# Two attention and expert layers: x loaded in five pieces, own semaphores for the maxima, first expert weights split earlier, new instruction orders

### What does this kernel compute?

```python
x = x + jnp.tanh(g_xattn[0]) * _L0_xattn_ref(_layernorm(x), ctx_1024, ctx_1024, ...)
x = x + jnp.tanh(g_ffn[0]) * _L0_ffn_ref(_layernorm(x), L0_ffn_gate_w, ...)       # gelu
x = x + jnp.tanh(g_xattn[1]) * _L1_xattn_ref(_layernorm(x), ctx_1024, mask, ...)
x = x + jnp.tanh(g_ffn[1]) * _L1_ffn_ref(_layernorm(x), L1_ffn_router_w, ...)     # relu, capacity
# x, ctx_1024: (8, 256, 256) float32; expert weights 8 (layer 1: 7) x 256 x 1024 and back
```

### What was edited?

Attention: x comes in five transfers instead of two, interleaved with weights and context. Each of the four transfers of a batch's maxima has its own semaphore, and scores wait for their own one. The two copies of the queries on GpSimd become two steps with a semaphore each. Of the first normalised batches VectorE keeps one and GpSimd does the second. The step lists of all five queues are reordered, and the number of fillers changes (first batches: 62 before, 86 after; last batches: 42 before, 77 after, in each layer). Experts: the first weights (w1) of blocks 0 and 1 are split before anything else, an activation whose result nobody reads loads ScalarE's Gelu table early, block 1's inputs are turned after the first pair of products of block 0, and the last block's output is finished and scattered in two halves.

```diff
-        x_ld = [sem("x_ld0"), sem("x_ld1")]
+        x_ld = [sem(f"x_ld{i}") for i in range(XP)]          # XP = 5
-        m_ld = sem("m_ld")
+        m_ld = [sem(f"m_ld{c}") for c in range(CH)]
-        FIRST, LAST = 2, 2
+        FIRST, LAST = 1, 1
...
-            sp.dma_start(x[:, 0:QT, :], src[:, 0:QT, :]).then_inc(x_ld[0], 16)
...
-            sp.dma_start(x[:, QT:TT, :], src[:, QT:TT, :]).then_inc(x_ld[1], 16)
+            def load_x(i):
+                tiles = slice(i * QT, i * QT + QT) if i < XP - 1 else slice(i * QT, TT)
+                sp.dma_start(x[:, tiles, :], src[:, tiles, :]).then_inc(x_ld[i], 16)
...
@@ scores
                 if c == 0:
                     pe.wait_ge(k_masked, 2 * b + 2)
-                    pe.wait_ge(m_ld, 16 * CH * (b + 1))
+                pe.wait_ge(m_ld[c], 16 * (b + 1))
...
@@ vector, first steps of attention
             moments(0)
             normalise_rows(0)
             weight_low("wq")
+            weight_low("wk")
             inputs_low(0)
-            weight_low("wk")
+            weight_low("wv")
             moments(1)
-            weight_low("wv")
-            normalise_rows(1)
             moments(2)
...
@@ gpsimd, first steps of attention
             rows_scale(0)
             split_context(0)
-            rows_scale(1)
-            round_queries(0)
             value_ones()
             split_context(1)
-            split_context(2)
+            round_queries(0)
+            copy_queries(0)
+            normalise_rows(1)
...
@@ tensor, first and last steps of attention
-            fill_first(31)
+            fill_first(24)
             x_transpose(0)
-            fill_first(7)
+            fill_first(12)
             queries(0)
-            fill_first(4)
+            fill_first(8)
...
-            fill_last(19)
+            fill_last(31)
             router_turn(B - 1)
...
@@ experts, scalar and vector
-            for k in range(KC):
-                w1_high(0, k)
+            for b in range(2):
+                for k in range(KC):
+                    w1_high(b, k)
+            if layer == 0:
+                act.activation(unread[:, :], shared["tanh_g"][:, 0:1], ACT.Gelu)
             inputs_high(0)
...
-                    if jp == NP - 1 and b + 1 < blocks:
+                    if jp == (NP - 1 if b else 1) and b + 1 < blocks:
                         inputs_high(b + 1)
...
@@ experts, tensor
-                    if jp == NP - 2 and b + 1 < blocks:
+                    if jp == (NP - 2 if b else 0) and b + 1 < blocks:
                         turn(b + 1)
...
@@ experts, gpsimd
             def add_to_tokens(b):
-                pool.wait_ge(y_ready, b + 1)
+                if b < blocks - 1:
+                    pool.wait_ge(y_ready, b + 1)
                 if b:
                     pool.wait_ge(y_out[(b - 1) % 2], loaded(b - 1, QT))
...
                 for q in range(QT):
                     t = b * QT + q
+                    if b == blocks - 1:
+                        pool.wait_ge(last_ready, q + 1)
```

More of the change, by code:

```diff
@@ L31 @@
 HALVES = L0_BLOCKS * SB // P
-CB = 4
+CB, XP = 4, 5
 def spread(ap, axis, n):
@@ L203, in maxima_to_slots, with load_weight @@
                 sp.wait_ge(mt_ready, b + 1)
-                sp.wait_ge(q_round, 2 * b + 2)
+                sp.wait_ge(q_round, b + 1)
+                sp.wait_ge(q_copied, b + 1)
                 for c in range(CH):
                     first = HD if c % 2 == 0 else 0
-                    sp.dma_start(q_s[b % 3][c % 2][first:P:32, c // 2, :], m_t[c * HG:c * HG + HG, :]).then_inc(m_ld, 16)
+                    sp.dma_start(q_s[b % 3][c % 2][first:P:32, c // 2, :], m_t[c * HG:c * HG + HG, :]).then_inc(m_ld[c], 16)
             src = (dram["x1"][0:N, :] if layer else dram["x"]).rearrange("(t p) d -> p t d", p=P)
-            sp.dma_start(x[:, 0:QT, :], src[:, 0:QT, :]).then_inc(x_ld[0], 16)
-            sp.dma_start(w_raw["wq"][:, :, :], w3["wq"]).then_inc(wq_ld, 16)
+            def load_x(i):
+                tiles = slice(i * QT, i * QT + QT) if i < XP - 1 else slice(i * QT, TT)
+                sp.dma_start(x[:, tiles, :], src[:, tiles, :]).then_inc(x_ld[i], 16)
+            def load_weight(n, done):
+                sp.dma_start(w_raw[n][:, :, :], w3[n]).then_inc(done, 16)
+            load_x(0)
+            load_weight("wq", wq_ld)
             sp.dma_start(bq[:, :], dram["bq"]).then_inc(wq_ld, 16)
             load_context(0)
-            sp.dma_start(w_raw["wk"][:, :, :], w3["wk"]).then_inc(wk_ld, 16)
+            load_weight("wk", wk_ld)
             sp.dma_start(bk[:, :], dram["bk"]).then_inc(wk_ld, 16)
-            sp.dma_start(w_raw["wv"][:, :, :], w3["wv"]).then_inc(wv_ld, 16)
+            load_x(1)
+            load_weight("wv", wv_ld)
             sp.dma_start(bv[:, :], dram["bv"]).then_inc(wv_ld, 16)
+            load_context(1)
+            load_x(2)
             sp.dma_start(bo[:, :], dram["bo"]).then_inc(wo_ld, 16)
-            sp.dma_start(w_raw["wo"][:, :, :], w3["wo"]).then_inc(wo_ld, 16)
-            sp.dma_start(x[:, QT:TT, :], src[:, QT:TT, :]).then_inc(x_ld[1], 16)
-            for b in range(1, CB):
-                load_context(b)
+            load_weight("wo", wo_ld)
+            load_context(2)
+            load_x(3)
+            load_context(3)
+            load_x(4)
             sp.dma_start(gate_w[:, :, :], dram["gate_w"].rearrange("(k p) e -> p k e", p=P)).then_inc(gate_ld, 16)
@@ L324, in _ @@
             split_context(0)
-            rows_scale(1)
-            round_queries(0)
             value_ones()
             split_context(1)
-            split_context(2)
+            round_queries(0)
+            copy_queries(0)
+            normalise_rows(1)
+            round_queries(1)
+            normalise_rows(2)
             add_bias(0)
             add_bias(1)
-            normalise_rows(2)
+            split_context(2)
+            normalise_rows(3)
+            round_queries(2)
+            copy_queries(1)
             add_bias(2)
-            round_queries(1)
-            normalise_rows(3)
             split_context(3)
-            round_queries(2)
             add_bias(3)
+            copy_queries(2)
             for b in range(1, B - 3):
@@ L348, in _ @@
             router_rows(B - 4)
+            copy_queries(B - 1)
             router_rows(B - 3)
[L350 removed]
+            router_rows(B - 2)
             router_scale(B - 1)
@@ L396, in maxima @@
                 act.wait_ge(mt_ps, b + 1)
-                wait(act, m_ld, 16 * CH * b)
+                for c in range(CH):
+                    wait(act, m_ld[c], 16 * b)
                 act.activation(m_t[:, :], ps_max[0][0:H, :, :].rearrange("p q s -> p (q s)")[:, 0:S], ACT.Copy,
@@ L428, in _ @@
             weight_high("wq")
+            weight_high("wk")
             inputs(0)
             weight_high("wv")
-            weight_high("wk")
             queries(0)
+            scale_bias()
             keys(0)
             separate_keys(0)
+            inputs(1)
+            queries(1)
+            keys(1)
+            weight_high("wo")
             mask_keys(0)
[L436 to L440, removed]
             separate_keys(1)
-            mask_keys(1)
             inputs(2)
@@ L446, in _ @@
             probabilities(0, 0)
+            keys(2)
+            mask_keys(1)
             probabilities(0, 1)
-            keys(2)
+            separate_keys(2)
+            heads(0, 0)
             probabilities(0, 2)
+            maxima(1)
             inputs(3)
-            separate_keys(2)
+            probabilities(0, 3)
             mask_keys(2)
-            heads(0, 0)
-            maxima(1)
-            probabilities(0, 3)
             for b in range(1, B - 3):
                 queries(b + 2)
-                heads(b - 1, 1)
                 if is_batch(b - 2):
@@ L461, in _ @@
                 probabilities(b, 0)
+                heads(b - 1, 1)
                 keys(b + 2)
                 separate_keys(b + 2)
-                mask_keys(b + 2)
                 probabilities(b, 1)
                 outputs(b - 1)
+                inputs(b + 3)
                 heads(b, 0)
-                inputs(b + 3)
                 probabilities(b, 2)
@@ L471, in _ @@
                 probabilities(b, 3)
+                mask_keys(b + 2)
             queries(B - 1)
+            router_inputs(3)
             heads(B - 4, 1)
-            router_inputs(3)
             probabilities(B - 3, 0)
+            keys(B - 1)
             probabilities(B - 3, 1)
-            keys(B - 1)
+            separate_keys(B - 1)
+            mask_keys(B - 1)
             heads(B - 3, 0)
             outputs(B - 4)
-            separate_keys(B - 1)
-            mask_keys(B - 1)
             probabilities(B - 3, 2)
@@ L624, in _ @@
             take_maxima(0, 6)
+            values(1)
             take_maxima(0, 7)
             inputs_low(2)
+            weight_low("wo")
             take_maxima(1, 0)
@@ L714, in x_transpose @@
```

(151 more changed lines are left out.)

82 lines of the change are left out of this document (41 added, 41 removed).

### What does the profiler show before the change?

The page is one execution under the profiler, slowest core; times in us unless marked ns, Lnnn a source line. Parts: engine busy times, 40 slices in busy tenths (PEclk is TensorE's granted clock), DMA queues, the critical chain, the costliest instruction groups (busy, mean ns, idle before and its releaser), DMA issues. The chain is left out here.

```text
span 895.8 us, 17491 instructions
## 1 busy us (share of the span) xinstructions
PE 775.1 (87%) x6936; PEld 657.3 (73%) x6936; DVE 632.4 (71%) x1211; ACT 487.8 (54%) x728; POOL 402.1 (45%) x384
## 2 busy tenths in 40 slices
PE   5889999998448999999999985989999998348995
PEld 5656666656348999999999984666666666348995
DVE  3677776753758999999999942677776753848882
ACT  3266666553046666666677632276666663335540
POOL 3644444110144777777777432744445110233642
PEclk9799999999659999999999997699999999559998
DMA  7000000010356788878888527000000011765732
GB/s 223 1 28 13 26 26 26 25 50 25 105 209 226 242 247 236 243 230 239 236 237 237 159 24 217 7 15 25 26 26 26 25 49 46 200 185 197 231 83 30
DMA packets 48945, 105.32 MB, mean 118 GB/s; under 512 B 10080, under 2 KB 39264, under 8 KB 41184
## 3 DMA queue, kind: packets, MB, share of 16 engines
q0 software_dynamic: 20256, 69.43, 27.9%
q1 hardware_dynamic: 28608, 34.78, 11.7%
HBM read 85.17 MB, written 18.75 MB: 116 GB/s over the span
## 5 line engine op out<-in xcount | busy, mean ns | idle before, releaser
L544 DVE TENSOR_REDUCE mx_a<-ps_max_a 128x2 f32<-128x512 f32 x256 | 164.7, 686 | 57.5 <-PE ps_max_a L807 55.8
L73 PE MATMUL ps_h_e<-xe_t_e,w_e 128*128 128x256 f32 x480 | 141.1, 294 | 8.9 <-DVE xe_t_e L1649 8.9
L410 ACT ACTIVATE prob_a<-ps_st_a 128x2048 f32<-128x2048 f32 x64 | 120.0, 1876 | 44.6 <-PE ps_st_a L826 40.5
L74 PE MATMUL ps_h_e<-xe_t_e,w_e 128*128 128x256 f32 x480 | 137.9, 287 | 0.0
L75 PE MATMUL ps_h_e<-xe_t_e,w_e 128*128 128x256 f32 x480 | 137.9, 287 | 0.0
L73 PE MATMUL ps_y_e<-w_e,h_e 128*128 128x256 f32 x480 | 132.8, 277 | 0.0
L75 PE MATMUL ps_y_e<-w_e,h_e 128*128 128x256 f32 x480 | 132.8, 277 | 0.0
L74 PE MATMUL ps_y_e<-w_e,h_e 128*128 128x256 f32 x480 | 132.7, 276 | 0.0
L73 PEld LDWEIGHTS ps_h_e<-xe_t_e,w_e 128*128 128x128 f32 x480 | 95.5, 199 | 10.1 <-DVE xe_t_e L1649 10.1
L1493 POOL DMA_INDIRECT xe_e<-normalised_weighted,token_of x60 | 79.0, 1317 | 46.9 <-POOLq L61 19.9
L1515 POOL DMA_INDIRECT x<-y_e,token_of x46 | 79.0, 1717 | 34.5 <-ACT y_e L1569 18.9
(11 more groups left out here) (214 smaller groups left out, 1758.4 us busy)
## 6 DMA issues: line engine op xcount, KB each, us to landing
w_raw_w<-L_w SPq DMA_DIRECT2D x14, 1024.0 KB
ctx_raw_a<-ctx_t SPq DMA_DIRECT2D x16, 256.0 KB
normalised_weighted<-xr SPq DMA_DIRECT2D x16, 256.0 KB, 2.3
x_sb<-x SPq DMA_DIRECT2D x2, 1792.0 KB
x<-x_sb SPq DMA_DIRECT2D x8, 256.0 KB, 2.5
out<-x_sb SPq DMA_DIRECT2D x8, 256.0 KB, 2.5
out<-xr POOLq DMA_DIRECT2D x4, 512.0 KB, 8.1
q_s_a<-m_t_a SPq DMA_DIRECT2D x64, 4.0 KB
```

Source lines behind the costliest of these rows:

```text
L73: pe.matmul(out, lhs[0], rhs[0], start=start, stop=False)
L74: pe.matmul(out, lhs[1], rhs[0], start=False, stop=False)
L410: act.activation(prob[n % 2][:, :, :, :], ps_st[:, :, :, :], ACT.Exp, scale=HD ** -0.5).then_inc(prob_ready, 1)
L544: dve.tensor_reduce(mx[:, q, h:h + HG + 1:HG], ps_max[j][:, :, :], AX.X, ALU.max).then_inc(max_done, 1)
```

### How long did it take before?

| | |
|---|---|
| time, median of 3 runs | 894.67 us (892.39 to 896.09) |
| the profiled execution's own time | 897.58 us |
| its span | 895.8 us |
| mean granted TensorE clock | 0.927 |
| busy: TensorE (PE) | 775.1 us, 87% |
| busy: VectorE (DVE) | 632.4 us, 71% |
| busy: ScalarE (ACT) | 487.8 us, 54% |
| busy: GpSimd (POOL) | 402.1 us, 45% |
| TensorE busy, 0 to 20 us | 11.69 of 20 us |
| TensorE busy, 20 to 60 us (clock 0.83) | 34.90 of 40 us |
| TensorE busy, 60 to 200 us (middle of attention, layer 0) | 133.48 of 140 us |
| TensorE busy, 240 to 270 us (routing, start of experts; clock 0.56) | 11.83 of 30 us |
| TensorE busy, 330 to 420 us (middle of experts) | 90.00 of 90 us |

### Faster or slower?

New time over old: 0.9745, so faster.

The kernel takes 872.1 us (median of four runs, 871.26 to 872.65) against 895.38 us before: 0.9745 of the time, 95% interval 0.9719 to 0.977. That is 23 us less.

A forecast was written before the change was run, and what follows sets the result against it. TensorE was taken to set the pace almost everywhere, leaving gains in waits at stage starts. The terms 8 + 6 + 2 - 4 gave 12 us, from 894.7 to 882.7; predicted 883 us, 8 times in 10 between 871 and 895.

The forecast's parts named there:

- The start of attention: Start of attention: x in pieces and wv split earlier bring the first score product to about 19.7 us; 8 us saved.
- The orders: Middle of attention: TensorE is busy for 95%, so new orders alone can win little; no term in the sum.
- The experts: Start of the experts: earlier turning and w1 splitting for the second block remove about 3 us per layer; 6 us.
- The maxima: Scores in attention that wait for their own transfer of maxima save at most 2.7 us; counted as 2 us.
- The last block's halves: End of the experts: halving the last block's output saves next to nothing, as the scatter before still holds the first.
- The fillers: Attention: some 60 more fillers per layer, most falling into waits; 2 us per layer counted as lost, 4 us.
- The way in which the kernel could have become slower: TensorE in attention: fillers and new order delay ready work, 22 us against 16 gained, 901 us; slower by over 0.5% 0.07.
- the total of 12 us: Whole kernel: summed saving of 8 + 6 + 2 - 4, or 12 us, from 894.7 to 882.7 us.

### Why was the prediction right in direction and range and too small in size?

**The main cause.** No single part makes the 23 us. Three make it, in this order of size alone: x in five pieces, with the loads rearranged (0.9903 of before, which is 8.7 us of 895), the new orders of attention, measured with their semaphores and fillers (0.9946, 4.8 us), and the expert stage (0.9951, 4.4 us). Together they are worth about 5 us more than their product; the intervals of the four measurements leave room for 1 to 9 us. The traces show why: the pieces and the orders need each other. In what follows the start of attention runs from its first filler to the transposing of the first batch's maxima, the middle from there to that of the eighth batch, and the end from there to the last logits. The pieces with the old orders save 13.1 us in the two starts of attention and the profiled run loses 5.9 again in the middles; the orders with the old loads save 10.1 us in the middles (6.8 and 3.3) and 3.1 in the ends, and lose 6.4 in the starts. Only with both does each keep its gain: 12.9 us in the middles and ends, and in the starts 7.1 us in the profiled run of the changed kernel, 12.0 in that of a kernel that differs from it in one wait later on.

**The start of attention: right in mechanism.** I said that the wait for the one large transfer of x held wv, the first queries and the first score product, at 23.87 us, and that it would come at 19.7. With the pieces alone it came at 20.21. In the changed kernel it came at 21.43, as VectorE now takes the low part of wk ahead of that of the first inputs: TensorE stood idle for 1.70 us in front of the first queries, and for 0.74 us with the pieces alone. The added fillers in front of them held nothing up. I counted 8 us for both layers; the two traces give 6.1 and 1.0. The second is small because x landed late in layer 1 in that trace; with the first scores waiting for all four transfers of maxima again, which comes after the start, both starts together gave 12.0 us. So the start could give more than I counted: 4 us was the delay of the first product alone, and behind it the kernel before ran at half clock (0.83 of full speed on the mean from 20 to 60 us), the changed one at 1.00.

**The orders: the step that failed.** I wrote that new orders alone can win little, as TensorE was busy for 95% of the middle, and gave them nothing. The middles and ends gave 12.9 us of the 25.1 between the two profiled runs, and the orders without the pieces gave 13.2 us there. A batch in steady state took 22.26 us before, and TensorE was busy for 21.51 of them; now it takes 21.85 and TensorE is busy for 21.70. One such period of after (stretch, length, busy us and instructions of PE, PEld, DVE, ACT and POOL, granted clock, DMA share, GB/s):

```profile
96.24:118.09 21.85, 21.70 (x225) 15.30 (x222) 16.08 (x34) 14.74 (x18) 10.96 (x13) 1.00 0.08 26
```

and one of before:

```profile
105.40:127.66 22.26, 21.51 (x225) 15.30 (x223) 16.09 (x34) 15.02 (x18) 10.99 (x13) 1.00 0.08 25
```

The other 5% was not out of reach: 0.75 us of idle time in a batch became 0.15, and 0.4 us a batch is 5 to 6 us over both layers. Part of the rest is the clock. Before, TensorE ran at half clock (1.2 of 2.4 GHz) in 20.4 us of the start and middle of layer 0, and in none of it after. What it costs can be read within the kernel before: the last two batches of the middle took 42.5 us in layer 0, with 6.8 us of half clock, and 39.6 us in layer 1, with none: 2.9 us. The remaining 4 to 5 us, the larger part of them in the ends, are not divided further. I had the clock of 0.83 from 20 to 60 us in my table and put no price on it.

**The experts: right, a little large.** I counted 6 us for two waits of 2.9 us in the second blocks; the expert stage alone measured 4.4 us. In layer 0 its stage is 4.5 us shorter, more than the 3 counted: the wait of 2.92 us is gone and a wait of 1.48 us for the third block's inputs has come in, but the clock, which had fallen to half for 3.4 us right behind the old wait, now stays up. I had no term for that. In layer 1 it is 0.8 us shorter, since the earlier turn of the second block's inputs waits 2.60 us for their gather.

**The maxima: wrong.** I counted 2 us for semaphores of their own. With the first scores waiting for all four transfers again, all else new, the kernel took 869.26 us, 0.9717 of before, against 0.9745. The wait that comes back is 2.4 us over the span, and each middle is 0.7 us longer; in the profiled runs a start of layer 1 that went 5.0 us better outweighed it.

**The last block's halves: right by the rows, not tested by a run of their own.** I counted nothing. The scatter of the last block waited for the landing of the one before, 3 us before the change and 2.5 after, with its rows ready beforehand both times.

**The fillers: a cost that did not come.** I counted 4 us as lost. With the old numbers in the new kernel the time was 0.9748 of before, with the new ones 0.9745; in the old kernel the new numbers gave 1.0005. They cost nothing that could be measured, and they did some good in one place: with the old numbers in the new kernel the start of layer 0 had 10.2 us of half clock and was 2.8 us longer, with the new ones it had none. The way in which the kernel could have become slower, fillers and a new order in front of ready work in every batch, didn't come about: a batch became shorter, 21.85 us for 22.26. So the total of 12 us was short by 11: 12.9 us in the middles and ends had no term, and the misses of the other terms nearly cancelled, which is luck.

**What stays open.** Why the clock falls late in the middle. In the middle of layer 0 all four kernels with the old orders had stretches of half clock and none of the four with the new orders had, so the orders are tied to it. But just ahead of one TensorE was busy for 10.25 of 10.40 us, in the kernel before:

```profile
150.00:160.40 10.40, 10.25 (x119) 7.22 (x117) 6.22 (x15) 6.16 (x7) 4.52 (x6) 1.00 0.16 54
160.40:163.80 3.40, 3.40 (x22) 2.75 (x14) 1.53 (x4) 1.88 (x1) 0.00 (x0) 0.50 0.00 0
```

The Trainium skill, in "TensorE: Matmul & The Clock Gate", section "What's actually happening", says that the clock is set by how busy TensorE has been recently, with two levels of 1.2 and 2.4 GHz. The two levels are what the rows show; the busy time in the rows doesn't tell why it fell here. Open as well is why x landed late in layer 1 in two of eight traces, and whether that is the 2.8 us between the changed kernel (872.1 us) and the one that waits for all maxima (869.26 us). The intervals of their two ratios overlap, though the four times of the one all lie above the four of the other; no run tested the cause.

### What carries over to other kernels?

Where engines take their steps in order, one late transfer holds every step behind the instruction that waits for it, on each engine in turn; cut a large load so that each consumer waits for its own piece, and set the orders and the loads together, since either alone gave part of its gain back here (orders alone 4.8 us, pieces alone 8.7 us, expert stage alone 4.4 us, all three 23 us). An engine that is busy for 95 or 97% of a stage isn't at its end: part of the remaining idle time could be won here. Price a lowered clock when it stands in the table: it cost time here on top of the waits. And look at what the order in which two transfers land does to a neighbouring engine: 1.9 us of lateness of one transfer became 5.0 us of TensorE's time.

### What did the runs show of the hardware?

VectorE's two normalising instructions took 3.41 us instead of 0.74 when GpSimd had begun a chain of five instructions (a cast, a subtraction, three memsets) 0.06 to 0.07 us before them, in two of eight traces, both times those in which x had landed 1.9 us late. The Trainium skill, in "SBUF — State Buffer", section "SBUF: two separate sides", says that VectorE and GpSimd share a pair of ports under an exclusive lock, for VectorE instructions in a two-port mode or with two inputs in SBUF (the latter only against a GpSimd instruction that reads SBUF): whichever starts first has the pair for its whole instruction, and the other blocks. The trace agrees as far as it goes: VectorE's first instruction took 0.61 us, the second 2.80 us, and the second ended 0.14 us after the last of the memsets, so it stood behind several instructions in a row; which mode VectorE was in, the rows don't show. With the old numbers of fillers VectorE began 0.11 us ahead of GpSimd's cast at this place, and its two instructions took 1.03 us.

The clock fell to half for 3.4 us after TensorE had been busy for 10.25 of 10.40 us, and also right behind an idle stretch of 2.92 us. 24 more fillers at the start of each attention and 35 more at its end moved the time by less than the interval of the measurement in either kernel. They left the half clock of the first 60 us as it was in the old kernel; in the new one the first start had 10.2 us of it with the old numbers and none with the new.
